# 32 moving columns in place of 64 in the matmuls of a spectral mixing loop

### What is the reference?

```python
def _L0_conv_ref(x, w1, w2):             # 32 x 32 modes kept at each end of the first axis
    x_ft = jnp.fft.rfftn(x, axes=(1, 2), norm='ortho')
    out_ft = jnp.zeros((batch, spatial[0], spatial[1] // 2 + 1, CO), dtype=jnp.complex64)
    out_ft = out_ft.at[:, :M1, :M2, :].set(jnp.einsum('bxyi,ioxy->bxyo', x_ft[:, :M1, :M2, :], w1))
    out_ft = out_ft.at[:, -M1:, :M2, :].set(jnp.einsum('bxyi,ioxy->bxyo', x_ft[:, -M1:, :M2, :], w2))
    return jnp.fft.irfftn(out_ft, s=spatial, axes=(1, 2), norm='ortho')
...
x = x + _L0_conv_ref(_gn(x), L0_conv_w1, L0_conv_w2)
x = x + _L1_conv_ref(_gn(x), L1_conv_w_re, L1_conv_w_im, L1_conv_idx0, L1_conv_idx1)
```

### Which lines change?

The moving operand of L829 is taken as it is (32 columns) and written to the 32 columns of its own `y`. `doubled` is no longer called in this loop; the loads, the number of matmuls and every semaphore stay.

```diff
                                 for r in range(2):
-                                    rhs, out_y = doubled(dst, y, xn[half][:, ky, 1 - r:3 - r, :])
+                                    rhs, out_y = xn[half][:, ky, 1 - r:3 - r, :], dst[:, :, y, :]
                                     for part in range(P // MT):
                                         rows = slice(MT * part, MT * part + MT)
                                         last = nc.tensor.matmul(out_y[rows], wo[half][rows, ky, r], rhs[rows],
```

### What did one profiled run look like?

How to read it: one execution, slowest core, us unless ns; L and a number is a source line. 1 busy time by engine, 2 the same in 40 slices (tenths; PEclk the granted TensorE clock), 3 DMA queues, 4 the chain that set the end, 5 groups by cost and what they waited for, 6 DMA issues and landing times.

```text
span 1277.1 us, 31757 instructions
## 1 busy us (share of the span) xinstructions
PE 1209.5 (95%) x13240; PEld 752.0 (59%) x13240; DVE 789.7 (62%) x1055; ACT 497.6 (39%) x776; POOL 493.9 (39%) x476
## 2 busy tenths in 40 slices
PE   4999999999999799976899999999999999999995
PEld 2566566656665699976855455555554545555542
DVE  5787877687768678786554544555445454454544
ACT  1444444444444579951324233242332424324220
POOL 6877777777777545552301030110301111011000
PEclk9999999999999999998899999999999999999998
DMA  9988988887889468837368999999999999999998
GB/s 365 346 329 341 346 304 346 330 346 302 348 327 287 86 111 143 141 48 236 101 230 340 415 430 425 424 426 420 430 425 427 422 421 430 426 426 422 426 426 371
DMA packets 150862, 426.00 MB, mean 334 GB/s; under 512 B 98624, under 2 KB 98752, under 8 KB 134896
## 3 DMA queue, kind: packets, MB, share of 16 engines
q1 hardware_dynamic: 139280, 288.71, 61.4%
q0 software_dynamic: 11488, 135.88, 25.9%
HBM read 290.35 MB, written 134.22 MB: 332 GB/s over the span
## 4 chain that ended last, share of the span: by engine, by line
PE 47%; DMA 3%; DVE 0%; DVEq 0%; issue 0%; ACT 0%; POOL 0%
PE ps L1398 34%; PE ps L1383 11%; PE ps L480 2%; DMA right_mem<-x 2%; DMA out<-right_mem 1%; DVE right_mem L1462 0%; DVEq L1320 0%; ACT work_mem L1425 0%; POOL right_mem L1354 0%
## 5 line engine op out<-in xcount | busy, mean ns | idle before, releaser
L1398 PE MATMUL ps<-work_mem,ct 128*128 128x512 f32 x1024 | 477.3, 605 | 5.5 <-DVE right_mem L1462 2.9
L1014 DVE BATCH_NORM_STATS2 right_mem<-work_mem 128x512 f32 (+1 forms) x512 | 307.0, 680 | 104.5 <-DMA work_mem<-x 104.0
L1398 PEld LDWEIGHTS ps<-work_mem,ct 128*128 128x128 f32 x1024 | 181.9, 189 | 195.2 <-issue 142.1
L1462 DVE TENSOR_TENSOR right_mem<-ps,right_mem 128x1024 f32<-128x1024 f32 x128 | 156.4, 1224 | 225.0 <-PE ps L1398 158.9
L1425 ACT COPY work_mem<-ps 128x512 f32<-128x512 f32 x248 | 133.5, 588 | 356.5 <-PE ps L1383 356.5
L693 PE MATMUL ps<-work_mem,ct 128*32 128x512 f32 x1024 | 248.0, 605 | 0.0
L1462 DVE TENSOR_TENSOR left_mem<-ps,left_mem 128x1024 f32<-128x1024 f32 x128 | 156.7, 1225 | 91.3 <-PE ps L1398 86.9
L1383 PEld LDWEIGHTS ps<-ct,work_mem 64*128 64x128 f32 x2048 | 126.8, 191 | 93.0 <-issue 92.8
L507 POOL TENSOR_TENSOR right_mem<-work_mem 128x1024 f32<-128x1024 f32 x64 | 153.2, 2394 | 67.6 <-PE ps L701 44.1
L507 POOL TENSOR_TENSOR ct<-work_mem 128x1024 f32<-128x1024 f32 x64 | 153.4, 2397 | 36.1 <-PE ps L701 36.0
L1383 PE MATMUL ps<-ct,work_mem 64*128 64x128 f32 x2048 | 150.1, 288 | 1.6 <-PEq L493 1.6
(11 more groups left out here) (140 smaller groups left out, 1133.2 us busy)
## 6 DMA issues: line engine op xcount, KB each, us to landing
work_mem<-x SPq DMA_DIRECT2D x128, 1024.0 KB, 9.0
out<-right_mem SPq DMA_DIRECT2D x31, 2048.0 KB, 13.3
left_mem<-x POOLq DMA_DIRECT2D x30, 2048.0 KB, 14.7
out<-left_mem SPq DMA_DIRECT2D x30, 2048.0 KB, 15.3
right_mem<-x POOLq DMA_DIRECT2D x29, 2048.0 KB, 14.7
work_mem<-w SPq DMA_DIRECT2D x64, 256.0 KB, 4.6
left_mem<-x POOLq DMA_DIRECT2D x8, 512.0 KB, 7.0
right_mem<-x POOLq DMA_DIRECT2D x8, 512.0 KB, 8.6
```

Of the source, the lines that this page charges most:

```text
L1014: last = nc.vector.bn_stats(bn[:, 4 * i + 2 * k + wh, 6 * g:6 * g + 6], xr[:, 2 * wh:2 * wh + 2, :, CG * g:CG * g + CG])
L1398: last = nc.tensor.matmul(bank(2 * (e % 2) + d), bh[:, P * t:P * t + P], uu[:, 1024 * j + 512 * d:1024 * j + 512 * d + 512], start=True, s ...
L1462: nc.vector.tensor_tensor(piece, bank(2 * (e % 2), 2), piece, ALU.add).then_inc(y_taken[e % 2], 1)
```

### How fast was the old version?

| | before |
|---|---|
| median of 3 runs | 1280.06 us (1279.88 to 1280.24) |
| profiled execution | 1278.91 us, span 1277.1 us |
| PE busy | 1209.5 us (95%) |
| DVE, ACT, POOL busy | 789.7, 497.6, 493.9 us |
| L829 PE, x4096, first to last start | 124.8 us busy, 441.3 to 572.6 us |
| L829 PEld, x4096 | 123.7 us busy, 138 ns mean |
| mean granted clock of the span | 0.987 |

### What was expected?

TensorE, busy 124.96 of 132.00 us, was taken to bound the first layer's mixing loop. At a low clock 4096 matmuls at 46 to 53 ns add 58 to 86 us; 1280 + 80 = 1360 us, range 1277 to 1370.

### What happened to the run time?

Slower: a run takes 6.5% more time than it did.

The kernel with 32 moving columns took 1362.02 us (median of 4 runs, 1361.35 to 1365.93), the kernel before 1280.07 us on the same chip (1279.88 to 1280.24). The ratio is 1.0645, 95% interval 1.0632 to 1.0659; ratios leave out runs more than 1.5% above the fastest of the same kernel. The profiled execution has a span of 1364.1 us, 87.0 more than the 1277.1 of before; at 1365.93 us it was the slowest of the four, 3.4 to 4.6 us above the others.

What follows compares the result with a forecast made beforehand.

Steps and rivals of the forecast that it cites:

- TensorE bounds the loop: First layer's mixing, 441 to 573 us: TensorE busy 124.96 of 132.00 us, ScalarE 107.19, VectorE 102.08; slower TensorE felt in full.
- At full clock the second 32 columns are free, because the loads need as long: Mixing loop: matmul every 29 to 30 ns, 64-column loads 55 to 58 ns; dropping columns wins about nothing, 1280 us.
- With half of the streaming the clock stays down: Mixing loop, entered at half clock: with 32 columns, held likelier than not to stay down for most of it.
- The loads slow with the clock, to 46 to 53 ns a matmul: Mixing loop at low clock: 128-column load pair 0.50 us, not 0.30; 4096 matmuls take 190 to 218 us, not 132.
- The sum, 58 to 86 us more in the loop, all on the path, 1360 us: Mixing loop growth, felt in full; taken near the upper end, 1280 + 80 = 1360 us; slower given 0.60.
- The other side, a clock that rises and holds (1280 us): Mixing loop: clock rises as before and holds, 1280 us, not slower; a time within 0.2% was given 0.30.

### Why was the prediction right, and what it mis-sized?

The cause of the 82 us is TensorE's clock. With 32 moving columns it stays at half (0.50, 1.2 GHz) for the whole loop of the first layer's mixing, where with 64 it rises to full (2.4 GHz) 3 to 4 us into the loop; and the weight loads, which the change leaves alone and which set the pace, slow with the clock: 223 ns each in place of 138. A matmul instruction starts every 53 ns in place of 29 to 30, and the loop lasts 218.4 in place of 131.3 us.

- **TensorE bounds the loop.** Right. After the change it ran without a gap from 447 to 663 us, while VectorE waited 110.2 us for it.
- **At full clock the second 32 columns are free, because the loads need as long.** Right, and shown twice. With the operand doubled to 64 for every second column of modes only, the clock was full, half of the matmuls streamed 32 columns, as many ran per microsecond (43 against 42), and the time was 1280.69 against 1281.13 us. With loads of 32 columns in place of 64, and 32 moving ones, a matmul started every 16 ns at full clock, so neither the columns nor a fixed cost had held the 29 ns.
- **With half of the streaming the clock stays down.** Right as an outcome. It had been held likelier than not, not derived, and the forecast of 1360 us hangs on that call. The kernel itself bears it out: behind the loop the next layer's matmuls, with the same weights' size and 64 columns, started at half clock too and had the full one some 4 us on, where 218 us of 32 columns had not brought it. The runs show that the clock is cause and not companion of the slower pace: when four turns of 64 columns were followed by four of 32, the 32-column matmuls went at the old pace for 17 us while the clock read 1.00 (42 under way in a microsecond) and at little more than half of it once it read 0.50 (24). That kernel took 1305.69 us.
- **The loads slow with the clock, to 46 to 53 ns a matmul.** Right, at the upper end: 53 ns. Halving the weight columns at half clock took it from 54 to 27 ns. The lower end came from one pair of 128-column loads that took 0.50 us in place of 0.30, which was a poor measure: the rows of the loop itself, 25 matmuls in a microsecond at half clock against 42, already pointed to the upper end.
- **The sum, 58 to 86 us more in the loop, all on the path, 1360 us.** The lower bound has a slip: 4096 matmuls at 46 ns are 188 us, so 56 more and not 58. Of the range the sum took 80 us, with no other reason than "near the upper end"; 87.1 were measured. "All on the path" was off by 4.3: VectorE had caught up with TensorE, and the chain behind the loop was shorter by that. The two misses, 7.1 too few and 4.3 too many, leave 2.8, which is why 1360 came so near to 1362.02 us; that much is luck.
- **The other side, a clock that rises and holds (1280 us).** It did not happen. The row it leaned on, a stretch with TensorE busy for 1.79 of 4.00 us at 1.00, showed a clock already up, and a full clock does outlive thinner work: for 17 us in the kernel whose last four turns streamed 32. This loop enters at half clock behind a wait of 4 us, and has to lift it.

The Trainium skill, TensorE: Matmul & The Clock Gate, "Part 1: The HAM clock gate (the "warmup" mystery)", says that the throttled state is the default and that activity releases it, and its table has two states, 1.2 and 2.4 GHz. The trace agrees on the two levels: 0.50 from 447 to 663 us after the change, 0.50 and then 1.00 in the kernel before. But work under way was not enough to release it here: TensorE was busy for all of those 216 us and the clock stayed at 0.50. The same page, "LDWEIGHTS (loading the stationary operand)", has the load's time go by its columns and not its rows. The trace agrees on both: at half clock loads of 64 rows with 64 and with 32 columns measured 54 and 27 ns a matmul, and at full clock seven loads of 64 columns over 128 rows followed each other at 58 ns, as those over 64 rows do on average on one row group of the loop (59 ns).

What stays open: what decides when a full clock falls under 32 columns. In the one profiled run of 64 and then 32 columns it fell some 2 us after a pause of 0.69 us of TensorE, while one of 0.27 us near 517 us had not brought it down, and no run isolated it. Open too is what exactly keeps the clock from rising: the columns were halved at one setting of the loads, and the kernel with halved loads changed more than one thing. An attempt to give the streaming back by separate matmuls on the full array (1585.6 us) did not settle anything on the clock, as each pair of instructions added 0.87 us at half clock and the array, by an estimate from 466 ns for 512 columns at full clock, streamed for no larger part of the time.

### What carries over to other kernels?

Before cutting moving columns that look wasted, see what sets the pace of the matmuls: where the loads do, the columns cost nothing, and what they stream may be what keeps the clock up. Read the granted clock in the stretch, and compare the pace at both levels in the trace of before; it prices the fall ahead of the change. If less work is wanted, cut the loads first: with moving columns and loads both halved (though half of the outputs were left out) the clock rose and TensorE ran ahead. It won nothing in this kernel, 1281.41 us, as TensorE then waited 21.2 us for ScalarE and 15.0 for GpSimd.

### What was not expected of the hardware?

- Behind four turns of 64 columns a full clock survived 17 us of matmuls with half of the columns, and then fell for the remaining 81 us of the loop. The times of that kernel spread over 20 us (1289.43 to 1309.26), against 8 us for the kernel before over 19 runs.
- Three quarters of the columns, 64 and 32 in alternation, were as good as all: 1.00 in the loop from 449 us on but for a dip behind a longer wait of TensorE (0.94 between 530 and 560 us), which the kernel before has too (0.94 there), and no time lost.
- One full-array matmul of 128 columns between small ones on two row groups (two instructions) cost 0.87 us at half clock, nearly twice the 0.47 us in which its columns stream by the same estimate.
- Matmul instructions of 64x32 weights and 32 columns on two row groups started every 16 ns at full clock. The Trainium skill, TensorE: Matmul & The Clock Gate, "Wait — 56ns, not 53.3ns?", gives about 25 ns as the least start-to-start time however few the columns. The starts of this run are closer than that, and the measurement decides; they are spread over two row groups, so that one group has a start every 32 ns on average.
